# Softmax heads of a four-layer decoder: 64-row score products, query and key stacks laid out by DMA

### What is the reference?

```python
# layer 0 (q, k, v pass silu first; its per-head scales are multiplied in), layer 3 (rope on Q and K first)
scores = jnp.einsum('bhnd,bhmd->bhnm', q_dir, k_dir)
...
scores = jnp.where(mask, scores, -jnp.inf)
probs = jax.nn.softmax(scores, axis=-1)
out = jnp.einsum('bhnm,bhmd->bhnd', probs, v)
out = out.transpose(0, 2, 1, 3).reshape(B, N, D)
return out @ Wo.T

# layer 2
attn = jnp.einsum('nqhd,nkhd->nqkh', q, k) * scale
attn = jax.nn.softmax(attn, axis=-2)
z = jnp.einsum('nqkh,nkhd->nqhd', attn, v).reshape(n, s, d)
z = jnp.einsum('nqd,de->nqe', z, Wout)
return x + z
```

### Which lines change?

`self_attention_heads` is renamed `square_heads` and now serves layer 1 alone; the softmax layers get `softmax_heads`:

- The projection leaves queries and keys of two groups side by side, so that one transpose per tile turns 128 columns at once. At the start of a layer PE turns all four pairs of groups in fp32, ACT and DVE split each into three bf16 parts, and the parts are stored to a DRAM scratch. From there 24 DMAs per group, all issued by SyncE, lay out the stacks `qT` and `kT`: per head slot one of 24, one of 16 and one of 8 rows of 1 KB.
- Each product contracts over 64 rows, at the upper or lower half of the array (`tile_position`); `kT` is no longer held twice with zeros.
- GpSimd alone builds the queries that carry the maxima, from the projection's output, and makes the shift; ACT copies them after the transpose.
- The transposed scores have no mask matmul; GpSimd zeroes the masked weights after the exponential with `affine_select`. The mask of the plain scores is added in two 64-column matmuls.
- Banks 0, 1 and 7 form a ring for scores, shifted queries and output; `probs` has three buffers. There are no hardware loops in these heads.
- `kT` and `qT` are allocated once and their constant rows set at the start of the kernel. Layer 3's rotation works pair by pair; layer 0's scaling follows the new layout.

```diff
-def self_attention_heads(core, cfg, qk, v, attn):
+def square_heads(core, cfg, qk, v, attn):
...
-        self_attention_heads(core, cfg, qk, v, attn)
+        (square_heads if cfg.kind == "square" else softmax_heads)(core, cfg, qk, v, attn)
         self_attention_out(core, cfg, w, attn)
 
...
+def softmax_heads(core, cfg, qk, v, attn):
...
+    U = 2 * TPB
+    S = 12 if cfg.causal else 16
+    LAST = GROUPS - 1
+    AHEAD = 8 if cfg.causal else 10
+    RING = (0, 1, 7)
+    STACKED = 3
...
+        def steps_at(g, u):
+
+            if u <= 3:
+                first, last = [AHEAD + n * (S - AHEAD) // 3 for n in (u - 1, u)]
+                return [(g + 1, i) for i in range(first, last)] if g + 1 <= LAST else []
+            first, last = [n * AHEAD // (U - 3) for n in (u - 4, u - 3)]
+            return [(g + 2, i) for i in range(first, last)] if g + 2 <= LAST else []
+
+        def ring_order():
+
+            order = [("scores", 0, i) for i in range(S)] + [("scores", 1, i) for i in range(AHEAD)] + [("q2", 0, 0)]
+            for g in range(GROUPS):
+                for u in range(1, U + 1):
+                    order += [("scores", *step) for step in steps_at(g, u)]
+                    if u == 5 and g > 0:
+                        order.append(("out", g - 1, 0))
+                    if u == 6 and g < LAST:
+                        order.append(("q2", g + 1, 0))
+            return order + [("out", LAST, 0)]
+
+        order = ring_order()
+        place = {item: n for n, item in enumerate(order)}
...
+        def lay_out(sp, g):
+
+            p, b = divmod(g, 2)
+            done = laid_out[g % 4]
+            for slot in range(SLOTS):
+                pair, half = divmod(slot % GH, 2)
+                rows = scratch[p, (b * SLOTS + slot) * DH:(b * SLOTS + slot + 1) * DH, :, :].rearrange("r n s -> n r s")
+                at = half * STACK
+                if slot < GH:
+                    to = qT[:, g % 4, pair, :]
+                    wholes = (rows[0:3], rows[0:2], rows[0:1])
+                else:
+                    to = kT[:, g % 4, pair, :]
+                    wholes = [rows[i:i + 1].to_broadcast([n, DH, SEQ]) for i, n in ((0, 3), (1, 2), (2, 1))]
+                for whole, first, n in zip(wholes, (0, 3, 5), (3, 2, 1)):
+                    sp.dma_start(to[at + first * DH:at + (first + n) * DH, :], whole).then_inc(done.handle, 16)
...
+        def stack_queries(pool, link, g):
...
+        def make_shift(pool, link, g):
+
+            pool.wait_ge(max_done.handle, max_done.at((g + 1) * S))
+            top = maxes[g % 2][:, :, :].rearrange("p t h -> p (t h)")
+            high, mid, low = [stack[g % 2][:, :, SHIFT + i] for i in range(3)]
+            link(pool.tensor_scalar(top, top, -1.0, None, ALU.mult))
+            link(pool.tensor_copy(high, top))
+            link(pool.tensor_tensor(shift_rest[:, :], top, high, ALU.subtract))
+            link(pool.tensor_copy(mid, shift_rest[:, :]))
+            pool.tensor_tensor(low, shift_rest[:, :], mid, ALU.subtract).then_inc(shift.handle, 1)
...
+        def mask_weights(pool, g, u):
+
+            kt, pair = divmod(u, 2)
+            pool.wait_ge(exp_done.handle, exp_done.at(g * U + u + 1))
+            at = probs[(g * TPB + kt) % 3][:, 2 * pair:2 * pair + 2, kt * P:(kt + 1) * P]
+            pool.affine_select(at, at, [[0, 2], [1, P]], ALU.is_ge, 0.0, base=0, channel_multiplier=-1)\
+                .then_inc(masked.handle, 1)
+
+        def pool_group(pool, link, g):
+            for u in range(1, U + 1):
+                if u == 4 and g < LAST:
+                    make_shift(pool, link, g + 1)
+                if cfg.causal and u < U:
+                    mask_weights(pool, g, u)
+                if cfg.causal and u == U and g < LAST:
+                    mask_weights(pool, g + 1, 0)
+                if u == 2 and g < LAST:
+                    take_v(pool, g + 1)
+                if u == 6 and g + 2 <= LAST:
+                    stack_queries(pool, link, g + 2)
+
+
...
+        def scores(pe, g, i):
+
+            item = ("scores", g, i)
+            qt, heads, width = score_steps()[i]
+            if i == 0:
+                pe.wait_ge(laid_out[g % 4].handle, laid_out[g % 4].at((g // 4 + 1) * 3 * SLOTS * 16))
+            wait_emptied(pe, item)
+            half = heads[0] % 2
+            tile = dict(tile_position=(half * STACK, 0))
+            for n, h in enumerate(heads):
+                out = ring_bank(item)[:, n * width:(n + 1) * width]
+                last = pe.matmul(out, qT[rows_of(half), g % 4, h // 2, qt * P:(qt + 1) * P],
+                                 kT[rows_of(half), g % 4, h // 2, 0:width], start=True, stop=not cfg.causal, **tile)
+                for part in range(2 if cfg.causal else 0):
+                    at = width - P + part * STACK
+                    last = pe.matmul(out[:, at:at + STACK], core.mask_halves[rows_of(half), part, :],
+                                     core.ident_halves[rows_of(half), :], start=False, stop=part == 1, **tile)
+            last.then_inc(ring_full.handle, 1)
...
+        def scores_T(pe, g, u):
+
+            kt, pair = divmod(u, 2)
+            if u == 0:
+                pe.wait_ge(q2_ready.handle, q2_ready.at(g + 1))
+                if g == 0:
+                    pe.wait_ge(rest_done.handle, rest_done.at(GROUPS // 2))
+            if g > 0 or u >= 2:
+                pe.wait_ge(exp_done.handle, exp_done.at(g * U + u - 1))
+            q_from = first_query(kt)
+            for half in range(2):
+                last = pe.matmul(core.bank[2 + 2 * (u % 2) + half][:, 0:SEQ - q_from],
+                                 kT[rows_of(half), g % 4, pair, kt * P:(kt + 1) * P],
+                                 q2T[g % 2][rows_of(half), pair, q_from:SEQ], start=True, stop=True,
+                                 tile_position=(half * STACK, 0))
+            last.then_inc(st_done.handle, 1)
...
+        def tensor_group(pe, g):
+
+            for u in range(1, U + 1):
+                if u < U:
+                    scores_T(pe, g, u)
+                elif g < LAST:
+                    scores_T(pe, g + 1, 0)
+                for step in steps_at(g, u):
+                    scores(pe, *step)
+                if u == 1 and g > 0:
+                    values(pe, g - 1, TPB - 1)
+                if u == 5 and g > 0:
+                    output_T(pe, g - 1)
+                if u == 6 and g < LAST:
+                    shifted_T(pe, g + 1)
+                if u in (3, 5, 7):
+                    values(pe, g, u // 2 - 1)
+
+
...
+        with nc.Block() as block:
+            @block.sync
+            def _(sp):
+                for p in range(GROUPS // 2):
+                    sp.wait_ge(low_done.handle, low_done.at(p + 1))
+                    sp.dma_start(scratch[p], split[:, p, :, :]).then_inc(parts_out.handle, 16)
+                    sp.wait_ge(parts_out.handle, parts_out.at(16 * (p + 1)))
+                    if p < 2:
+                        lay_out(sp, 2 * p)
+                        lay_out(sp, 2 * p + 1)
+                for g in range(4, GROUPS):
+                    sp.wait_ge(st_done.handle, st_done.at((g - 3) * U))
+                    lay_out(sp, g)
+
...
+            @block.tensor
+            def _(pe):
+                for p in range(GROUPS // 2):
+                    turn(pe, p)
+                for i in range(S):
+                    scores(pe, 0, i)
+                for i in range(AHEAD):
+                    scores(pe, 1, i)
+                shifted_T(pe, 0)
+                scores_T(pe, 0, 0)
+                for g in range(GROUPS):
+                    tensor_group(pe, g)
+                values(pe, LAST, TPB - 1)
+                output_T(pe, LAST)
+
...
+            @block.scalar
+            def _(act):
+                for p in range(GROUPS // 2):
+                    act.wait_ge(turned.handle, turned.at(p + 1))
+                    act.copy(split[:, p, 0, :], core.bank[2 + p][:, :]).then_inc(high_done.handle, 1)
+                    act.wait_ge(rest_done.handle, rest_done.at(p + 1))
+                    act.copy(split[:, p, 1, :], remains[p % 2][:, :]).then_inc(mid_done.handle, 1)
+                copy_shifted(act, 0)
+                weights(act, 0, 0)
+                for g in range(GROUPS):
+                    scalar_group(act, g)
+                copy_output(act, LAST)
...
+            @block.vector
+            def _(dve):
+                for p in range(GROUPS // 2):
+                    dve.wait_ge(high_done.handle, high_done.at(p + 1))
+                    dve.tensor_tensor(remains[p % 2][:, :], core.bank[2 + p][:, :], split[:, p, 0, :], ALU.subtract)\
+                       .then_inc(rest_done.handle, 1)
+                    dve.wait_ge(mid_done.handle, mid_done.at(p + 1))
+                    dve.tensor_tensor(split[:, p, 2, :], remains[p % 2][:, :], split[:, p, 1, :], ALU.subtract)\
+                       .then_inc(low_done.handle, 1)
```

(64 more changed lines are left out.)

207 lines of the change are left out of this document (200 added, 7 removed).

### What did one profiled run look like?

How to read it: one execution, slowest core, us unless ns; L and a number is a source line. 1 busy time by engine, 2 the same in 40 slices (tenths; PEclk the granted TensorE clock), 3 DMA queues, 4 the chain that set the end, 5 groups by cost and what they waited for, 6 DMA issues and landing times. The chain is left out here.

```text
span 1146.7 us, 17141 instructions
## 1 busy us (share of the span) xinstructions
PE 806.7 (70%) x5453; PEld 485.0 (42%) x5506; DVE 654.9 (57%) x1801; ACT 516.5 (45%) x742; POOL 266.4 (23%) x477
## 2 busy tenths in 40 slices
PE   2598847797328779899967988863549987726660
PEld 1355433644113338577742333241325544526660
DVE  5777546511775444311148878468687673755683
ACT  3466623220139944322214777622337663306671
POOL 0422026100132111000013211020033301337663
PEclk9799977699659999799986999985579997958895
DMA  7000000000000000111000000000000000034742
GB/s 278 1 1 1 1 1 1 1 1 1 0 0 1 1 1 1 47 38 37 27 1 0 1 1 0 1 1 1 1 1 2 2 0 1 4 123 138 182 123 75
DMA packets 20524, 31.42 MB, mean 27 GB/s; under 512 B 2725, under 2 KB 11941, under 8 KB 20105
## 3 DMA queue, kind: packets, MB, share of 16 engines
q1 hardware_dynamic: 18472, 26.50, 7.1%
q0 software_dynamic: 1984, 4.07, 1.8%
HBM read 27.48 MB, written 3.08 MB: 27 GB/s over the span
## 5 line engine op out<-in xcount | busy, mean ns | idle before, releaser
L637 ACT ACTIVATE l_attn_probs<-psum 128x1024 f32<-128x1024 f32 (+3 forms) x256 | 195.9, 786 | 106.4 <-PE psum L568 65.9
L670 DVE TENSOR_REDUCE l_attn_maxes<-psum 128x1 f32<-128x512 f32 (+2 forms) x320 | 189.4, 631 | 62.4 <-PE psum L545 39.4
L541 PE MATMUL psum<-l_attn_kT,l_attn_qT 128*128 (+4 forms) x366 | 108.1, 340 | 18.3 <-DVE l_attn_maxes L670 12.5
L501 PE MATMUL psum<-ident_bf,l_attn_stack 128*128 128x128 bf16 x704 | 60.0, 234 | 79.1 <-DVE l_attn_stack L458 54.4
L583 PE MATMUL psum<-l_attn_probs,l_attn_v_now 128*32 128x512 f32 (+3 forms) x1024 | 105.6, 485 | 5.7 <-DVE l_attn_probs L708 4.5
L564 PE MATMUL psum<-l_attn_q2T,l_attn_kT 128*128 128x512 bf16 (+3 forms) x358 | 94.7, 326 | 3.1 <-ACT l_attn_probs L637 1.2
L138 POOL TENSOR_TENSOR rstd<-var_eps,minus_half 128x4 f32<-128x4 f32 x24 | 24.6, 1023 | 306.0 <-DVE var_eps L124 306.0
L644 ACT COPY l_attn_kT<-psum 64x1024 bf16<-64x1024 bf16 (+1 forms) x64 | 64.4, 1006 | 60.6 <-PE psum L501 59.4
L501 PEld LDWEIGHTS psum<-ident_bf,l_attn_stack 128*128 128x128 bf16 x704 | 46.6, 105 | 98.2 <-issue 78.9
L146 PE MATMUL psum<-constants,x_normed 128*128 128x128 f32 x96 | 30.1, 459 | 79.7 <-DVE x_normed L129 79.7
L156 ACT COPY x_normed_T<-psum 128x512 f32<-128x512 f32 x24 | 14.1, 586 | 127.7 <-PE psum L146 127.7
(11 more groups left out here) (314 smaller groups left out, 1626.0 us busy)
## 6 DMA issues: line engine op xcount, KB each, us to landing
l_ffn_w_up<-in_l_up SPq DMA_DIRECT2D x31, 256.0 KB, 4.2
l_ffn_w<-in_l_w SPq DMA_DIRECT2D x16, 256.0 KB, 2.7
l_ffn_w_down<-in_l_down SPq DMA_DIRECT2D x31, 129.0 KB, 3.2
w_l_ffn<-in_l_ffn SPq DMA_DIRECT2D x1, 1474.0 KB, 15.9
constants<-in_consts SPq DMA_DIRECT2D x1, 1366.0 KB, 7.0
l_ffn_y<-l_ffn_answers SPq DMA_DIRECT2D x4, 256.0 KB, 3.6
w_context<-in_context SPq DMA_DIRECT2D x1, 792.0 KB, 11.7
w_l_ffn<-in_l_ffn SPq DMA_DIRECT2D x1, 768.0 KB, 16.5
```

The costliest lines, as they stand in the source:

```text
L501: last = pe.transpose(transposed(bank)[:, pair, t * P:(t + 1) * P], stack[p][:, t, slot + 2 * pair:slot + 2 * pair + 2, :], core.ident_bf)
L541: last = pe.matmul(out, queries_of(g, h // 2, slice(qt * P, (qt + 1) * P)), keys_of(g, h % 2, h // 2, slice(None), slice(0, width)), start ...
L637: act.activation(probs[kt % 2][:, 2 * pair:2 * pair + 2, q_from:SEQ], src, ACT.Exp if softmax else ACT.Square, scale=cfg.scale).then_inc(e ...
L670: dve.tensor_reduce(maxes[:, qt, h:h + heads], core.bank[i % 2][:, 0:heads * width].rearrange("p (h w) -> p h w", h=heads), AXIS.X, ALU.ma ...
```

### How long did it take before?

| | us |
|---|---|
| median of 3 runs | 1149.44 (1146.72 to 1150.89) |
| the profiled execution, its own time | 1148.75 |
| its span | 1146.7 |
| PE busy | 806.7 (70%) |
| PEld busy | 485.0 (42%) |
| DVE busy | 654.9 (57%) |
| ACT busy | 516.5 (45%) |
| POOL busy | 266.4 (23%) |
| in 60 to 160 us (layer 0's heads and what follows): PE, DVE, ACT, POOL busy | 87.57, 59.18, 58.25, 17.76 |
| in 640 to 770 us (layer 2's heads and what follows): PE, DVE, ACT, POOL busy | 109.05, 88.94, 82.23, 24.71 |
| issue to landing of a 256 KB store to DRAM (`l_ffn_y`, median) | 3.6 |

### Did it help?

The edit cost 9.1% of the run time.

| | before | after |
|---|---|---|
| median, us | 1148.83 (1146.72 to 1150.89, 4 runs) | 1253.84 (1251.9 to 1255.21, 4 runs) |
| ratio | | 1.0913, 95% interval 1.0887 to 1.0939 |

The kernel is 105 us slower, outside the range that the prediction gave.

A forecast was written before the change was run, and what follows sets the result against it. SyncE's DMA queue was to bound causal groups (11.3 us) and VectorE layer 2's (11.7 us); 16 us more in each of two causal layers and 5 less in layer 2 sum to +27, giving 1176 us (1128 to 1214, 8 in 10).

The forecast's parts named there:

- the issue queue: Softmax layers' stack layout: SyncE issues a DMA in about 0.47 us, so 24 take 11.3 us per group.
- 16 were forecast: Each of two causal layers: 40 + 8 x 11.3 + 4 = 134 us, 16 us more than before.
- VectorE's maxima: Layer 2 in steady state: 16 maxima of 0.684 us plus the divide, about 11.7 us per group.
- 5 were to be gained: Layer 2: 42 + 8 x 11.7 + 4 = 140 us, 5 us less than before.
- the first exponential: Layer start: group 1's score steps stand ahead of it, so it comes at about 40 us instead of 21.
- The prediction's sum: Causal layer: 40 us to the first exponential, eight groups of 11.3 us, 4 us at the end: 134 us.
- the free-running pace: Groups without the layout queue's limit: about 11.7 us in layer 2, about 10 us in causal layers.
- Taking the mask off TensorE: Softmax heads: mask products of the transposed scores leave TensorE, which set the pace before; no separate size given.
- The transposes, copies and stacking: Softmax heads: two thirds of bf16 stack transposes leave TensorE, key/query copies ScalarE, stacking VectorE; no separate size given.
- The way to a faster kernel: Layout DMAs issue in about 0.33 us, causal groups take 9.5 us, about 1129 us; faster by over 0.5%: 0.27.

### Why was the prediction wrong?

**The main cause.** The changed kernel is 105 us slower because SyncE issues 192 small layout DMAs and 4 stores per softmax layer one after another, 15.1 us per group of heads, while the other engines could do a causal group in 8.7 us. TensorE waited 165.8 us for those stacks, in all 24 groups. With the same stacks laid out by 60 DMAs per layer the kernel took 1093 us, 160 us less, and the wait was 32.4 us.

**The mechanism was right, its size was not.** The prediction named the issue queue as what would set the pace and took 0.47 us per DMA, from DMAs of another stage whose rows lie behind one another, so 11.3 us per group. Measured were 0.71, 0.62 and 0.43 us for the three shapes, 0.625 us from one DMA to the next: 15.1 us per group, 3.8 us more. That price is the step that failed. It makes about 30 us in each causal layer, which lost 45.5 and 44.1 us where 16 were forecast. In layer 2 the low price also put the wrong engine in the lead: the prediction let VectorE's maxima set 11.7 us per group there, just above the queue's 11.3, and at 15.1 the queue set the pace in this layer too, which lost 17.6 us where 5 were to be gained. Together these three misses are 80 us, which covers the 78 us between the predicted 1176 and the measured 1254. When the layout was issued as 24 plain blocks of 16 rows per group, at 0.46 us each, the kernel took 1217 us, although its stores took 26 us of the queue per layer instead of 10. A price per DMA was taken from transfers of a different shape, and the upper end of the range (1214) left no room for a dearer one.

**Where the path runs.** The prediction let the first exponential come late because group 1's scores stand ahead of it. It did come late (77.8 us instead of 52.1), but that is not what cost: with those scores moved behind group 0's third step the changed kernel took 1256 us, no less. While a queue sets the pace, only the landing of the last group's stacks counts. The prediction's sum runs over the first exponential (40 us), eight groups behind it and 4 us at the end; with 15.1 us per group it gives 165 us for a causal layer, and layer 0 took 163, counted from 30.8 us, where its heads began before the change. That it fits so well is luck: the first exponential came at 47 us, the queue then had 90 us of layout left, not eight groups' worth, and the layer ended 26 us behind it, not 4. Giving ScalarE's queue 24 of a layer's 196 DMAs saved 37 us, close to the 45 us that SyncE then no longer spent.

**What the other parts are worth.** The forecast of the free-running pace, about 10 us per causal group and 11.7 in layer 2, was near: 8.7 and 12.3 us with 60 DMAs. (The terms that it names for layer 2, 16 maxima of 0.684 us and a divide of 0.29, add up to 11.2.) The terms behind it are shown only in part. Taking the mask off TensorE brings nothing by itself: as 64-row products on TensorE it costs 1.5 us in the whole kernel. Products on the halves of the array bring 16 us (1109 us with 128-row products), about 4 of them from zeros that need not be set at the start. A bank less in the ring, of which the prediction said nothing, costs 55 us: with two banks the kernel took 1148 us, and TensorE waited for banks to be emptied; but the kernel before used three banks too, in another way, so this is not what the ring gained. The transposes, copies and stacking that the change takes from TensorE, ScalarE and VectorE, which the prediction named first, were not put back in any run, and what they bring is not shown. The measured gains of single parts need not add up, since each was taken away alone.

**The other side.** The way to a faster kernel that the prediction gave was a cheap issue, 0.33 us per DMA, with a layout at 8 us per group and 1129 us in all. No layout DMA had a median under 0.42 us, so it did not come about. What did make the kernel faster was fewer DMAs: 1093 us, and 1086 us with the stores sent off part by part.

**What stays open.** Why blocks of parts make an issue dearer (0.43, 0.62, 0.71 us for one, two, three) no run shows. The lower granted clock of the changed kernel's heads (0.69 against 0.94 in layer 0) can't have set the layer's end as long as the queue was issuing, since the queue never waited for TensorE; for the 26 us behind the last layout, at 0.87, it is estimated at 3.4 us at most in each causal layer (6.8 us at 0.50, half of that at 1.00), and this was not measured apart.

### What carries over to other kernels?

When work moves to DMA, count the DMAs and multiply by the issue time of that very shape on one queue; bytes and landing times can both be small while the queue sets the pace. Before spending a second queue, look for an order of the data in DRAM in which one DMA with plain rows replaces many: here a walk over seven blocks turned 24 DMAs into 4. And test a bundle of changes with its worst part taken out: with the layout in few DMAs this one was worth 56 us (1149 to 1093), which the many DMAs hid.

### What did the runs show of the hardware?

- One matmul of 128 rows between products of 64 rows costs far more than itself: sixteen per causal group took the kernel from 1093 us to 1171 and 1187, twice as many masks in 64-row form to 1095 us, and 128 rows in all score products to 1109 us. At the high clock the starts of such alternating matmuls lay 0.16 us apart, while a pair of 64-row products of 128 columns, one on each half, took 0.23 us together.
- In the kernel with these sixteen matmuls, TensorE was busy by the profile from 60 us on without a pause, and yet it ran layer 0's heads up to about 130 us at a granted clock of 0.50 (1.2 GHz), 21.1 us per group, and then at 1.00 (2.4 GHz), 12.9 us per group. Before the stretch it had waited 10.2 us for the first stacks. This is one profiled execution, the slowest of four.
- The issue of a layout DMA from SyncE took 0.42 to 0.71 us by the shape of its source, a store of 384 KB whose rows lie behind one another 0.35 us, and two queues (SyncE's and ScalarE's) issued side by side, 24 DMAs in 15.2 and 15.7 us.
